# Graph attention and a mixture of experts on one core: neighbouring groups of the mixture overlap, and the rounds of a batch are issued in clusters

## The diff under test

Slots 0 and 1 of a group now run among slots 46 and 47 of the group before (`OVERLAP`), with waits of their own for the banks and buffers, and slots from 2 on lie two places later. The rounds of a batch are issued by TensorE at its third and its last chunk (`CLUSTER`), and not at the chunk of each. The second bias goes into the rows of the second layer by a third product with one row of ones, and VectorE's add of it to each group is gone. VectorE's steps "attention", "stats", "norm" and "biased" are done for two tiles at a time at two ticks.

```diff
@@ -47,6 +47,7 @@
 RING_BATCHES = 5
 RING = RING_BATCHES * BATCH
 GATHERS = 4
+CLUSTER = 3
 STRIP = 32
 STRIPS = P // STRIP
 STRIDE = 4
@@ -82,6 +83,18 @@
 def rounds_at(chunk, last):
     return [(t, r) for t in range(1 if last else GT) for r in range(rounds_in(t, last))
             if tick_of(t, r, last) == chunk]
+def rounds_issued_at(chunk, last):
+    q = chunk % BATCH
+    if chunk == chunks_in(last) - 1 or q == BATCH - 1:
+        first = chunk - q if last and q < CLUSTER else chunk - q + CLUSTER
+    elif q == CLUSTER - 1:
+        first = chunk - q
+    else:
+        return []
+    return [pair for c in range(first, chunk + 1) for pair in rounds_at(c, last)]
...
@@ -1049,7 +1068,7 @@
         def tensor_step(pe, i, c, last):
             jb, q = c // BATCH, c % BATCH
             of_batch = rounds_of_batch(jb, last)
-            for tile, r in rounds_at(c, last):
+            for tile, r in rounds_issued_at(c, last):
                 slot = of_batch.index((tile, r))
                 n = i * GT + tile
                 if slot == 0:
...
@@ -1154,9 +1173,10 @@
             pe.wait_ge(s_xT, n + 1)
             pe.wait_ge(s_row, n + 1)
             for k in range(KC):
-                mm = nc.tensor.matmul(ps[:, bank, 0:F + 2], xT[:, slot, k, :], w_aug[:, 1, k, 0:F + 2],
-                                      start=k == 0, stop=k == KC - 1)
-            mm.then_inc(s_mm, 1)
+                nc.tensor.matmul(ps[:, bank, 0:F + 2], xT[:, slot, k, :], w_aug[:, 1, k, 0:F + 2],
+                                 start=k == 0, stop=False)
+            nc.tensor.matmul(ps[:, bank, 0:F + 2], g["ones_row"][0:1, :], g["bias_second"][0:1, :],
+                             start=False, stop=True).then_inc(s_mm, 1)
...
@@ -1651,8 +1671,9 @@
         "sync": {},
         "pe": {"transpose": 15, "logits": 19, "shares": 27, "share_T": 31},
         "act": {"deviation": 8, "transpose": 16, "split": 20, "softmax": 23},
-        "dve": {"bias": 0, "last_add": 2, "attention": 4, "stats": 6, "norm": 11, "softmax": 21, "split": 22,
-                "shares": 25, "prob": 27, "share_T": 29, "biased": 33}}
+        "dve": {"last_add": 2, "attention": 3, "attention_b": 5, "stats": 6, "stats_b": 7, "norm": 11,
+                "norm_b": 12, "softmax": 21, "split": 22, "shares": 25, "share_T": 29, "prob": 30, "biased": 32,
+                "biased_b": 34}}
     LATE = {"sync": 1, "pe": 0, "act": 0, "dve": 1}
     FIRST_SLOT = 26
...
@@ -1752,15 +1773,17 @@
         rank = {k: n for n, k in enumerate(hidden)}
-        AHEAD = {"last_add": 5, "bias": 6, "attention": 8, "stats": 10,
-                 "deviation": 12, "norm": 14, "transpose": 17, "logits": 20, "softmax": 23, "shares": 26,
-                 "share_T": 29, "biased": 32, "split": slots.index(("hidden", 0, X - 1, KC - 1, 5)) + 1,
+        AHEAD = {"last_add": 5, "attention": 8, "attention_b": 8, "stats": 10,
+                 "stats_b": 10, "deviation": 12, "norm": 14, "norm_b": 14, "transpose": 17, "logits": 20, "softmax": 23, "shares": 26,
+                 "share_T": 29, "biased": 32, "biased_b": 32, "split": slots.index(("hidden", 0, X - 1, KC - 1, 5)) + 1,
                  "prob": SLOTS - 1}
+        OVERLAP = 2
         def slot_tick(k):
-            return FIRST_SLOT + CHUNKS * k // SLOTS
+            return FIRST_SLOT + CHUNKS * (k if k < OVERLAP else k + OVERLAP) // SLOTS
...
@@ -1815,14 +1838,19 @@
                 if ordered and c < LAST_CHUNKS:
                     edge(UNITS, c, True)
                 for tick, _, what, back in plan:
-                    if tick == c and not (back == 1 and isinstance(what, int)) and not isinstance(what, tuple):
+                    if tick == c and not (back == 1 and isinstance(what, int) and what >= OVERLAP) \
+                            and not isinstance(what, tuple):
                         planned(UNITS, what, back, 1 if back == 0 else GT)
-            for group, tiles in ((UNITS - 1, GT), (UNITS, 1)):
-                for k in range(slots_of_group(tiles)):
-                    part(group, tiles, k)
-                    for p in AHEAD:
-                        if group < UNITS and AHEAD[p] == k:
-                            part(group + 1, 1, p)
+            for k in range(OVERLAP, SLOTS):
+                if k == SLOTS - OVERLAP:
+                    for first in range(OVERLAP):
+                        part(UNITS, 1, first)
+                part(UNITS - 1, GT, k)
+                for p in AHEAD:
+                    if AHEAD[p] == k:
+                        part(UNITS, 1, p)
+            for k in range(OVERLAP, slots_of_group(1)):
+                part(UNITS, 1, k)
...
@@ -2019,6 +2047,17 @@
                     nc.vector.scalar_tensor_tensor(own[:, tile, 0:W], own[:, tile, 0:W], loop_w[:, tile, :], sums,
                                                    ALU.mult, ALU.add).then_inc(parts.sums_added, 1)
+                HALVES = {name: (name, name + "_b") for name in ("attention", "stats", "norm", "biased")}
+                def tiles_of_half(k, tiles):
+                    return range(GT // 2, tiles) if k.endswith("_b") else range(min(GT // 2, tiles))
+                def count_half(ins, k, tiles):
+                    if tiles_of_half(k, tiles):
+                        ins.then_inc(s_c, 1)
+                    else:
+                        dve.sem_inc(s_c, 1)
...
-                    if k == "bias":
-                        dve.wait_ge(s_x, 16 * grp + 16)
-                        nc.vector.tensor_tensor(mine, mine, bias_second[:, :].unsqueeze(1).to_broadcast([P, tiles, F]),
-                                                ALU.add).then_inc(s_c, 1)
...
                         add(grp, tiles - 1, tiles == 1)
                     if k == "attention":
@@ -2060,28 +2095,35 @@
                             dve.wait_ge(parts.sums_added, grp * GT + tiles)
                         else:
                             dve.wait_ge(s_own, 16 * grp + 16)
+                        dve.wait_ge(s_x, 16 * grp + 16)
                         nc.vector.reciprocal(zinv[:, 0:tiles, :], own[:, 0:tiles, F:F + 1]).then_inc(s_c, 1)
-                        dve.wait_ge(s_c, grp * 5 + 2)
-                        for q in range(tiles):
+                        dve.wait_ge(s_c, grp * 6 + 1)
+                    if k in HALVES["attention"]:
+                        ins = None
+                        for q in tiles_of_half(k, tiles):
                             ins = nc.vector.scalar_tensor_tensor(my_tile(q), own[:, q, 0:F], zinv[:, q, :], my_tile(q),
                                                                  ALU.mult, ALU.add)
-                        ins.then_inc(s_c, 1)
-                    if k == "stats":
-                        dve.wait_ge(s_c, grp * 5 + 3)
+                        count_half(ins, k, tiles)
+                    if k in HALVES["stats"]:
+                        piece = HALVES["stats"].index(k)
+                        dve.wait_ge(s_c, grp * 6 + 3)
                         dve.sem_inc(s_turn, 1)
-                        for q in range(tiles):
+                        ins = None
+                        for q in tiles_of_half(k, tiles):
                             ins = nc.vector.bn_stats(stats[:, q, :], my_tile(q))
-                        ins.then_inc(s_c, 1)
-                        dve.wait_ge(s_c, grp * 5 + 4)
-                        dve.sem_inc(s_turn, 1)
-                        for q in range(tiles):
-                            ins = nc.vector.bn_aggr(mv[:, q, :], stats[:, q, :])
-                        ins.then_inc(s_st, 1)
+                        count_half(ins, k, tiles)
+                        if piece == 1:
+                            dve.wait_ge(s_c, grp * 6 + 5)
+                            dve.sem_inc(s_turn, 1)
+                            for q in range(tiles):
+                                ins = nc.vector.bn_aggr(mv[:, q, :], stats[:, q, :])
+                            ins.then_inc(s_st, 1)
                     if k == "norm":
                         dve.wait_ge(s_sq, grp + 1)
                         nc.vector.reciprocal(rstd[:, 0:tiles, :], rstd[:, 0:tiles, :]).then_inc(s_c, 1)
-                        dve.wait_ge(s_c, grp * 5 + 5)
-                        for q in range(tiles):
+                        dve.wait_ge(s_c, grp * 6 + 6)
+                    if k in HALVES["norm"]:
+                        for q in tiles_of_half(k, tiles):
                             nc.vector.tensor_scalar(xn[:, q, 0:F], my_tile(q), mv[:, q, 0:1], rstd[:, q, :],
                                                     ALU.subtract, ALU.mult).then_inc(s_xn, 1)
                     if k == "split":
...
@@ -2215,18 +2257,24 @@
                     if k == 0:
                         pe.wait_ge(s_wlo, NW)
                         pe.wait_ge(s_xlo, grp * KC + KC)
-                        pe.wait_ge(s_ya, 1 + grp * GT * X)
                     if not isinstance(k, int):
                         return
```

(25 more changed lines are left out.)

## What the kernel has to compute

```python
def gat_layer(x, src, dst, W, a_src, a_dst, bias, heads, out_ch):
    xW = (x @ W).reshape(n, heads, out_ch)
    e = leaky_relu(sum(xW * a_src)[src] + sum(xW * a_dst)[dst], 0.2)
    w = exp(e - segment_max(e, dst)[dst])
    alpha = w / segment_sum(w, dst)[dst]
    return segment_sum(xW[src] * alpha, dst) + bias
h = elu(gat_layer(layernorm(x), ..., W1, b1, heads=4, out_ch=64))
x = x + gat_layer(h, ..., W2, b2, heads=1, out_ch=256)
z = layernorm(x)                       # then the mixture, 8 experts
w = softmax(z @ Wr + br)
h = relu(bn(z @ W1[e] + b1[e])); h = relu(bn(h @ W2[e] + b2[e]))
x = x + sum_e w[e] * (h @ Wo[e] + bo[e])
```

## The kernel as it stood

| what | value |
|---|---|
| time, median of three | 2806.84 us |
| the profiled execution: its time, its span | 2804.41 us, 2802.2 us |
| TensorE busy, VectorE, ScalarE, GpSimd | 1888.0, 1546.5, 866.0, 1705.0 us |
| TensorE busy from 1663 to 1797 us, granted clock | 124.44 of 134 us, 0.99 |
| TensorE busy from 2330 to 2463 us, granted clock | 124.09 of 133 us, 0.97 |
| GpSimd waits for TensorE, 1450 to 2600 us | 210.5 us in 80 waits |
| GpSimd waits for TensorE, 250 to 1330 us | 26.2 us in 86 waits, longest 0.3 us |
| VectorE's add of the second bias to a group (L2054) | 1.23 us |
| chain that ended last, L2171 and L1063 | 29% and 7% of the span |

### Profiler output for the unedited kernel

How to read it: one execution, slowest core, us unless ns; L and a number is a source line. 1 busy time by engine, 2 the same in 40 slices (tenths; PEclk the granted TensorE clock), 3 DMA queues, 4 the chain that set the end, 5 groups by cost and what they waited for, 6 DMA issues and landing times.

```text
span 2802.2 us, 47585 instructions
## 1 busy us (share of the span) xinstructions
PE 1888.0 (67%) x15111; PEld 1210.4 (43%) x15111; DVE 1546.5 (55%) x3853; ACT 866.0 (31%) x1975; POOL 1705.0 (61%) x1736
## 2 busy tenths in 40 slices
PE   1724444454444444441388999989989999899888
PEld 1412221222212222220156666666666666666677
DVE  6845555555555555543456666566565665665552
ACT  1411111111111111111134445445444454454563
POOL 0067777777777777756776757557567565575100
PEclk9957666667666676675689999999999999999995
DMA  3445555555555555545644444444444444444100
GB/s 77 153 119 141 140 138 138 138 137 140 138 140 138 140 138 138 137 103 170 173 129 125 118 116 118 117 114 114 120 124 112 118 118 113 118 115 116 40 1 11
DMA packets 170185, 335.44 MB, mean 120 GB/s; under 512 B 36726, under 2 KB 115144, under 8 KB 170053
## 3 DMA queue, kind: packets, MB, share of 16 engines
q0 software_dynamic: 82176, 228.89, 31.7%
q1 hardware_dynamic: 86836, 104.51, 12.6%
q10 hardware_dynamic: 1060, 0.86, 0.1%
HBM read 314.33 MB, written 20.64 MB: 120 GB/s over the span
## 4 chain that ended last, share of the span: by engine, by line
PE 40%; DVE 5%; issue 4%; POOL 3%; ACT 1%; DMA 1%; DVEq 1%; ACTq 0%; POOLq 0%
PE ps L2171 29%; PE ps L1063 7%; POOL m_gathered_rows L834 3%; DVE m_xr L2146 1%; DVE m_h_lo L2132 1%; ACT m_h_hi L1982 1%; PE ps L2211 1%; PE ps L1042 1%; PE ps L2199 1%; DMA m_gathered_rows<-node_rows,m_gather_index 1%; PE ps L2192 0%; DVE m_onehot L962 0%; DVE m_onehot L978 0%; ACT m_h_f L1980 0%; DVE m_xr L2066 0%
## 5 line engine op out<-in xcount | busy, mean ns | idle before, releaser
L834 POOL DMA_INDIRECT m_gathered_rows<-node_rows,m_gather_index x856 | 876.7, 1024 | 470.2 <-issue 241.7
L834 POOL DMA_INDIRECT gathered_rows_e<-node_rows,gather_index_e x856 | 824.5, 963 | 267.3 <-issue 233.0
L1063 PE MATMUL ps<-gathered_rows_e,onehot_e 128*32 128x260 f32 x3578 | 370.3, 561 | 246.5 <-DVE gathered_rows_e L944 246.5
L1980 ACT ACTIVATE m_h_f<-ps,m_bn_t,m_bn_s 128x512 f32<-128x512 f32 (+1 forms) x416 | 313.5, 754 | 707.6 <-PE ps L2171 700.5
L2132 DVE TENSOR_TENSOR m_h_lo<-m_h_f,m_h_hi 128x512 fp32r<-128x512 f32 (+1 forms) x416 | 272.8, 659 | 459.0 <-ACT m_h_hi L1982 458.6
L1982 ACT ACTIVATE m_h_hi<-ps,m_bn_t,m_bn_s 128x512 fp32r<-128x512 f32 (+1 forms) x416 | 310.5, 746 | 0.0
L1063 PEld LDWEIGHTS ps<-gathered_rows_e,onehot_e 128*32 128x32 f32 x3578 | 136.3, 147 | 386.3 <-issue 350.2
L1063 PE MATMUL ps<-m_gathered_rows,m_onehot 128*32 128x257 f32 x3578 | 281.1, 411 | 24.3 <-DVE m_onehot L978 24.3
L923 DVE TENSOR_TENSOR e_sum_e<-gathered_rows_e,adm_e 128x28 f32<-128x28 f32 (+1 forms) x123 | 23.1, 188 | 483.7 <-DMA gathered_rows_e<-node_rows,gather_index_e 483.7
L1042 PE MATMUL ps<-table_now_e,onehot_t_e 128*128 128x24 bf16 x1024 | 46.6, 178 | 311.9 <-DVE onehot_t_e L903 304.5
L944 DVE TENSOR_TENSOR gathered_rows_e<-gathered_rows_e,ps 128x1820 f32<-128x1820 f32 (+1 forms) x123 | 249.7, 2030 | 0.3 <-ACT ps L859 0.3
(11 more groups left out here) (231 smaller groups left out, 2905.7 us busy)
## 6 DMA issues: line engine op xcount, KB each, us to landing
place_rows_e<-edge_places SPq DMA_DIRECT2D x123, 224.0 KB
m_place_rows<-edge_places SPq DMA_DIRECT2D x123, 224.0 KB, 3.5
gathered_rows_e<-node_rows,gather_index_e POOLq DMA_INDIRECT x856
m_gathered_rows<-node_rows,m_gather_index POOLq DMA_INDIRECT x856
node_rows<-acc SPq DMA_DIRECT2D x49, 132.0 KB, 1.9
node_rows<-acc SPq DMA_DIRECT2D x49, 129.0 KB
m_own<-node_rows SPq DMA_DIRECT2D x12, 516.0 KB
inp_f<-in_x_dram SPq DMA_DIRECT2D x48, 128.0 KB, 2.0
```

Of the source, the lines that this page charges most:

```text
L834: nc.gpsimd.indirect_dma_start(ring[:, c % RING, :], None, rows_dram, bass.IndirectOffsetOnAxis(idx[:, c // HALF, c % HALF:c % HALF + 1], ...
L1063: mm = nc.tensor.matmul(ps[strip, tile % 2, 0:W], onehot[:, jb % 2, slot, j, :], ring[:, chunk_of(tile, j, r) % RING, 0:W], start=j not in ...
L1980: nc.scalar.activation(h_f[:, r % 2, 0:T], product, ACT.Relu, bias=shift, scale=scale).then_inc(s_hf, 1)
```

## A guess before measuring

TensorE was taken to pace the second edge stage and GpSimd's gathers the first. Gains of 44, 36 and 7 us sum to 87 us, giving a forecast of 2720 us, range 2685 to 2765 us.

## Timing with the edit

The kernel now needs 2.8% less time.

The changed kernel takes 2728.97 us (median of four runs, 2724.36 to 2731.42), against 2806.54 us of the kernel before: a ratio of 0.9722, interval [0.9706, 0.9737], so 77.6 us less. (Beside the experiments the kernel before took 2808.64 and 2808.1 us.) The profiled execution took 2728.36 us.

What follows compares the result with a forecast made beforehand.

Steps and rivals of the forecast that it cites:

- the overlap and the bias that left VectorE: Second edge stage: overlapping group ends and removing VectorE's 1.23 us add save 4 us a group, times 11, 44 us.
- 36 us for the clusters: Second edge stage: 0.32 us per switch saved between rounds and products, counted as 3 us a group, times 12.
- the halves and the tail: VectorE's halved steps and the end of the run: together 7 us.
- the later slots keep clear of the softmax: Second edge stage: with overlap, later slots avoid the softmax; part of the 4 us a group.
- the one-row products for the bias: First edge stage: 49 more one-row products cost nothing, since GpSimd's gathers set the pace, one every 1.25 us.
- The rival's mechanism: Later rounds free the gathered-row ring later; GpSimd waits, adding 120 us, so 2840 us; chance of slower 0.04.

## Review

### Why the prediction was right in sum and wrong in its parts

The forecast was 2720 us, a gain of 87 us; the gain is 77.6 us. Three terms stood in it: 44 us for the overlap and the bias that left VectorE, 36 us for the clusters, 7 us for the halves and the tail. That the sum came so near is in part luck: the groups gained about half of what the first term gave the overlap, and the clock of the last group, which no term counted, gave about as much as was missing. In what follows, "nine groups" are those from the router's logits of the second group to those of the eleventh.

**The main cause is the clusters.** TensorE alternates between rounds (products 32 columns wide, which add gathered rows to their nodes) and the mixture's products (128 wide); a stretch is a run of rounds with no product of the mixture between them. In the trace before two rounds together took 1.01 us and two alone 1.14 us, and a product behind a round 1.58 us against 1.39 us: 0.32 us for a stretch of rounds saved. The clusters bring 27 stretches a group to 14. With them undone the kernel took 2784.35 us, 55.4 us more: 4.9 us a group, or 0.44 us for each of the 11 stretches that came back (14 to 25). Put alone into the kernel before, they gave 37.5 us (2770.65 us): 3.6 us a group, or 0.28 us for each of 13 stretches. The rest of the change without the clusters gave 24.3 us. What the clusters shorten is TensorE's busy time: alone they took it from 929.3 to 898.0 us in nine groups, while its waits stayed (84.4 and 83.4 us). It was not that rounds had waited for VectorE's one-hot matrices: those waits were 1.6 us before. The Trainium skill, "TensorEngine Tiling (Array Packing)", Tiling Modes, says that a change of the tiling mode drains TensorE. The trace agrees in that a stretch has a price of its own beside that of its rounds (0.13 us a stretch and 0.44 us a round, the same for one to four).

The waits and the clock explain most of the difference between 0.28 and 0.44 us. With the clusters undone in the changed kernel TensorE's waits are 5.5 us longer in nine groups. And by the trace's records the granted clock was at its low level, 0.50, for 41.0 us of the nine groups before and for 58.0 us with the clusters alone, but for 78.5 us with the clusters undone and for 75.1 us in the changed kernel. If half of that time is counted as lost, which is an estimate, and taken off TensorE's busy time (929.3 to 898.0 us, 940.7 to 902.9 us), a stretch less is worth 0.34 us in the first pair and 0.36 us in the second, near the 0.32 us that was forecast.

The term was counted at 3 and not 4.5 us a group, because rounds between products hide the path over ScalarE and VectorE. The size was right for clusters alone, the reason was not: there the waits for the subtraction grew from 45.7 to 58.2 us in nine groups, but those for the added outputs fell from 37.1 to 25.2 us. What took something off the gain was the clock, by the same estimate 0.9 us a group. In the changed kernel the waits for the subtraction are 31.0 us, and the two parts help each other: undone one by one they cost 55.4 and 41.6 us, 97 us together, where all of it gained 77.6 us. A part of that is the clock again: between the kernels without clusters the low level grew by 37.5 us of the nine groups with the overlap (and the bias and the halves), between those with clusters by 17.1 us.

**The overlap's term in the groups failed by size.** 4 us a group was expected for overlap and bias; with the overlap undone the kernel took 2770.58 us and a group 2.0 us more. Against the kernel without overlap, TensorE's waits in nine groups fall by 27.4 us (83.9 to 56.5). But 15.2 us of those left are new, 1.7 us a group for the turned shares of the softmax; the kernel without overlap has no such wait. The forecast said that the later slots keep clear of the softmax, and this step failed. The plan moves slots from 2 on to later ticks and leaves TensorE's shares and their product at 27 and 31; that this is why was not tried. And TensorE is busy on the mixture's products (L2213) for 684.7 us and not 676.7 us, with a mean granted clock of 0.96 and not 0.97. Both together, 15.2 + 7.9 us in nine groups, are 2.6 us a group, more than the 2 us that are missing.

**The bias and the halves gave nothing.** VectorE's 1.23 us add of the bias stood ahead of an addition for which TensorE waited 2.77 us, and was counted as if it ended that wait. TensorE's row in the trace before:

```profile
1942.11 0.73 PE L2171 MATMUL ps<-m_h_hi,m_w_hi 128*128 128x512 f32 x2 [2.77 <-DVE m_xr L2146]
```

With the add put back on VectorE the whole kernel took 2728.24 us, with the halves taken together 2730.81 us, against 2728.97 us. It is the same without the overlap: with the clusters alone the kernel took 2770.65 us, with the clusters, the bias and the halves 2770.58 us. In its profiled execution the kernel with the add put back took 0.9 us more a group, 7.9 us in nine groups; it had them back by an earlier start (the first group's logits came 3.7 us sooner), by 2.6 us less behind the last group's logits and by smaller differences between.

The earlier start goes with the one-row products for the bias, which were said to cost nothing. As long as GpSimd's gathers set the pace they do cost nothing: the last gather of the first edge stage ends at 1240 to 1241 us in all eight kernels that were run. But the first gather of the second stage starts at 1279 to 1281 us in the five kernels that have these products and at 1275 to 1276 us in the three without, and the first group's logits come at 1410 to 1415 us and at 1408 us. So 2 to 6 us are lost between the two stages.

**The tail was mis-sized: 21 us, and not a part of 7.** Nearly all of it is TensorE's clock. The busy time and clock in 10 us of the last tile's group (window; us, then busy and count of PE, PEld, DVE, ACT, POOL; clock; DMA share, GB/s), before:

```profile
2740.00:2750.00 10.00, 10.00 (x47) 9.81 (x48) 1.94 (x6) 4.70 (x12) 0.00 (x0) 0.50 0.01 2
```

after:

```profile
2700.00:2710.00 10.00, 9.16 (x76) 8.52 (x75) 3.42 (x11) 7.13 (x20) 0.00 (x0) 1.00 0.00 0
```

and with the clusters alone, without overlap:

```profile
2740.00:2750.00 10.00, 10.00 (x48) 9.81 (x47) 2.24 (x7) 5.01 (x13) 0.00 (x0) 0.50 0.00 0
```

In the low state the engine gets 47 products done in 10 us, in the high one 76. All three kernels without overlap (before, clusters alone, overlap undone) run this group at 0.50 and need 116 to 117 us from its logits to the end; the five with overlap run it at 1.00 and need 92 to 95 us. TensorE's timeline from the end of the group before it into the last tile's group, before the change:

```profile
2731.21 0.50 PE L2171 MATMUL ps<-m_w_hi,m_h_hi 128*128 128x256 f32 x2 [2.33 <-DVE m_h_lo L2132]
...
2731.79 0.40 PE L2171 MATMUL ps<-m_w_lo,m_h_hi 128*128 128x256 f32 x2
...
2732.29 0.63 PE L2171 MATMUL ps<-m_w_hi,m_h_lo 128*128 128x256 f32 x2
...
2736.91 0.41 PE L2171 MATMUL ps<-m_x_hi,m_w_hi 128*128 128x128 f32 x2 [1.06 <-DVE m_xr L2146]
2737.15 0.39 PE L2171 MATMUL ps<-m_x_hi,m_w_lo 128*128 128x128 f32 x2
...
2739.74 0.69 PE L2171 MATMUL ps<-m_h_hi,m_w_hi 128*128 128x128 f32 x2 [1.31 <-DVE m_h_lo L2132]
...
2742.79 0.63 PE L2171 MATMUL ps<-m_x_hi,m_w_lo 128*128 128x128 f32 x2
```

and after:

```profile
2679.22 0.51 PE L2213 MATMUL ps<-m_w_hi,m_h_hi 128*128 128x256 f32 x2 [1.03 <-DVE m_h_lo L2174]
...
2680.99 0.40 PE L2213 MATMUL ps<-m_w_hi,m_h_lo 128*128 128x256 f32 x2
...
2686.36 0.44 PE L2213 MATMUL ps<-m_h_hi,m_w_hi 128*128 128x128 f32 x2 [0.42 <-DVE m_h_lo L2174]
```

TensorE stood still for 2.33 us, and a microsecond later its products went from 0.40 to 0.63 us. Then they came back: at 2737.15 us a product of the last tile took 0.39 us. After two more gaps, of 1.06 and 1.31 us, the same kind of product took 0.63 us at 2742.79 us, and from there the clock stayed low to the end. The other two kernels without overlap have the same three gaps (2.3, 1.1 to 1.3 and 1.3 us). With overlap two products of the last tile stand in the first gap, 1.03 us are left of it, the next is 0.42 us long, and the clock does not fall. That the overlap keeps the clock up is shown by five kernels against three. Which of the gaps lowers it for good stays open: no kernel here has one of them without the others.

**The rival's mechanism is real, but not at this size.** It said that late rounds would free the ring of rows too late. With two clusters a batch it did not happen: in the first edge stage GpSimd waits 23.5 us for TensorE in 77 waits, longest 0.3, as before (26.2 us), and in nine groups of the second 106.8 us, less than before (193.6 us). With all rounds of a batch at its last chunk it did happen, in the second stage: VectorE waited 58.3 us for gathered rows in nine groups, where it had not waited for them at all, and the kernel took 2742.45 us, slower by 13.5 us than with two clusters.

### What to carry to other kernels

Where one engine alternates between two shapes of products, count the stretches and price one from the trace, by a stretch of one against a stretch of two: here a price of 0.32 us read from four rows stood between the 0.28 and the 0.44 us that two pairs of kernels gave, a part of their difference being the granted clock. Bundle only as far as the consumer of what the bundle frees has slack: two clusters a batch paid, and one was 13.5 us slower than two. Look at the granted clock of the last stage by itself: here three gaps of 4.7 us together stood ahead of its fall, and the end of the run took 21 us longer than where they were shorter.

### What was not expected of the hardware

In the last tile's group of the kernel before TensorE was busy for 10.00 of 10 us in each of four windows from 2740 us on, and the clock still stayed at 0.50 to the end of the run, for some 60 us; with the overlap it was busy for 8.7 to 9.3 us of 10 on the same products and stayed at 1.00. The Trainium skill, "TensorE: Matmul & The Clock Gate", Part 1, says that activity releases the throttle. The trace agrees inside the groups, where a slow stretch of the changed kernel that began at 1954.09 us ended within 4 us, but not in this last stage, where it stays low through those four windows. The same part warns that the trace's events of this gate have been seen to be unreliable; here 47 products against 76 in 10 us bear out that the level is real.

The one-row product of 258 columns, 49 times in a stage that GpSimd paces, left the end of that stage's gathers where it was (1240 to 1241 us); yet the kernels that have it start the next stage's gathers 2 to 6 us later.
